# Recommender kernel: one table's rows of every second tile fetched by SyncE, row by row, and output stores issued by ScalarE

### What does this kernel compute?

```python
h = relu(dense @ W0 + b0)               # 13 -> 512
h = relu(h @ W1 + b1)                   # 512 -> 256
b_mlp_out = h @ W2 + b2                 # 256 -> 128
emb = tables[n][emb_indices[n]]         # for each of 26 tables: [2048, 128]
T = concat([b_mlp_out[:, None, :], emb], axis=1)    # [2048, 27, 128]
Z = einsum('bnd,bmd->bnm', T, T)
Z_flat = Z[:, row, col]                 # the 351 pairs above the diagonal
out = concat([b_mlp_out, Z_flat], axis=1) @ Wp + bp # [2048, 512]
```

### What was edited?

In every second tile (slot 1) the rows of the last table (number 25) are no longer gathered by GpSimd. SyncE loads 32 row addresses at a time into registers and issues one DMA of 512 bytes for each of the 128 rows. VectorE computes these addresses for all eight odd tiles ahead of the loop, with four operations on 26 partitions. TensorE waits for these rows as well before the last group of an odd tile. ScalarE issues the output stores instead of SyncE.

```diff
+    BY_ROW = TABLES - 1
+    ROW_SLOT = SLOTS - 1
+    LOAD = 32
+    flat_tables = tables.rearrange("t v d -> (t v d)").rearrange("(a n) -> a n", a=1)
+    def pool_tables(s, k):
+        return [n for n in group_tables(k) if (s, n) != (ROW_SLOT, BY_ROW)]
...
 # SyncE
             with sp.Fori(0, STEPS) as i:
-                for s in range(SLOTS):
-                    sp.wait_ge(out_copied, SLOTS * i + s + 2)
-                    sp.dma_start(out_rows[bass.ds(SLOTS * i + s, 1), :, :].rearrange("a p n -> (a p) n"),
-                                 out_sb[s][:, :]).then_inc(stored[s], 16)
-                    sp.wait_ge(stored[s], 16 * (i + 1))
-                    sp.sem_inc(out_sb_free, 1)
+                sp.wait_ge(near_step, 4)
+                sp.wait_ge(idx_ready[ROW_SLOT], i + 1)
+                for first in range(0, P, LOAD):
+                    _, starts = nc.values_load_multi_w_load_instructions(
+                        near_idx[BY_ROW:BY_ROW + 1, bass.ds(i, 1), first:first + LOAD].rearrange("a b p -> a (b p)"),
+                        engines=[mybir.EngineType.SP], min_val=0, max_val=TABLES * VOCAB * D - D,
+                        skip_runtime_bounds_check_because="clamped to its table's rows by VectorE")
+                    for p, start in enumerate(starts):
+                        sp.dma_start(rows[ROW_SLOT][first + p:first + p + 1, BY_ROW, :],
+                                     flat_tables[:, bass.ds(start, D)]).then_inc(near_gathered, 16)
...
 # GpSimd
-                    for n in range(TABLES):
+                    for n in [n for k in range(GROUPS) for n in pool_tables(s, k)]:
                         pool.indirect_dma_start(
...
 # TensorE
-                        pe.wait_ge(gathered[s][k], 16 * len(group_tables(k)) * (i + 1))
+                        pe.wait_ge(gathered[s][k], 16 * len(pool_tables(s, k)) * (i + 1))
+                        if len(pool_tables(s, k)) < len(group_tables(k)):
+                            pe.wait_ge(near_gathered, 16 * P * (i + 1))
...
 # ScalarE
-                    act.wait_ge(out_sb_free, SLOTS * i + s + 1)
+                    act.wait_ge(stored[s], 16 * (i + 1))
                     act.activation(out_sb[s][:, :], out_ps[:, :], ACT.Copy).then_inc(out_copied, 1)
+                    act.wait_ge(out_copied, SLOTS * i + s + 2)
+                    act.dma_start(out_rows[bass.ds(SLOTS * i + s, 1), :, :].rearrange("a p n -> (a p) n"),
+                                  out_sb[s][:, :]).then_inc(stored[s], 16)
+            for s in range(SLOTS):
+                act.wait_ge(stored[s], 16 * (STEPS + 1))
...
 # VectorE, ahead of the loop
+            odd = raw_idx[:, :, ROW_SLOT:TILES:SLOTS].rearrange("n p j -> n j p")
+            dve.tensor_scalar(near_clamped[:, :, :], odd, float(VOCAB - 1), float(-VOCAB), ALU.min, ALU.max)\
+                .then_inc(near_step, 1)
+            dve.wait_ge(near_step, 1)
+            dve.tensor_scalar(near_wrapped[:, :, :], near_clamped[:, :, :], 0.0, float(VOCAB), ALU.is_lt, ALU.mult)\
+                .then_inc(near_step, 1)
+            dve.wait_ge(near_step, 2)
+            dve.scalar_tensor_tensor(out=near_wrapped[:, :, :], in0=near_clamped[:, :, :], scalar=float(BY_ROW * VOCAB),
+                                     in1=near_wrapped[:, :, :], op0=ALU.add, op1=ALU.add).then_inc(near_step, 1)
+            dve.wait_ge(near_step, 3)
+            dve.tensor_scalar(near_idx[:, :, :], near_wrapped[:, :, :], float(D), None, ALU.mult).then_inc(near_step, 1)
```

More of the change, by code:

```diff
@@ L76, in recommender_kernel @@
         idx = [sb(f"idx{s}", [P, TABLES], i32) for s in range(SLOTS)]
+        near_clamped = sb("near_clamped", [TABLES, STEPS, P])
+        near_wrapped = sb("near_wrapped", [TABLES, STEPS, P])
+        near_idx = sb("near_idx", [TABLES, STEPS, P], i32)
         dense_sb = sb("dense_sb", [P, TILES, FEATURES])
@@ L121, in recommender_kernel @@
         gather_begun = sem("gather_begun")
+        near_step = sem("near_step")
+        near_gathered = sem("near_gathered")
         gathered = [[sem(f"gathered{s}_{k}") for k in range(GROUPS)] for s in range(SLOTS)]
@@ L138, in recommender_kernel @@
         out_copied = sem("out_copied")
-        out_sb_free = sem("out_sb_free")
         stored = slot_sems("stored")
@@ L293, in _ @@
                 act.sem_inc(first, 1)
-            act.sem_inc(out_sb_free, SLOTS)
+            for s in range(SLOTS):
+                act.sem_inc(stored[s], 16)
             act.wait_ge(idx_loaded, 16)
```

### Where does the old version spend its time?

The page is one execution under the profiler, slowest core; times in us unless marked ns, Lnnn a source line. Parts: engine busy times, 40 slices in busy tenths (PEclk is TensorE's granted clock), DMA queues, the critical chain, the costliest instruction groups (busy, mean ns, idle before and its releaser), DMA issues.

```text
span 542.9 us, 11498 instructions
## 1 busy us (share of the span) xinstructions
PE 339.6 (63%) x4960; PEld 212.2 (39%) x4960; DVE 96.2 (18%) x117; ACT 124.2 (23%) x182; POOL 394.0 (73%) x423
## 2 busy tenths in 40 slices
PE   2395648972697628966388745667258761787426
PEld 2263333641455314543245524244144531445213
DVE  3021111111211211211112111202012120211111
ACT  3231201412132301322113221322112221131211
POOL 4777777777777777777777777777777777777750
PEclk9767765686767756776577665978556895667857
DMA  6333433333343333434334343333434334343330
GB/s 154 67 54 54 74 56 71 52 56 70 51 72 53 72 54 50 72 52 71 54 65 61 51 72 52 72 53 57 66 55 69 52 72 53 52 72 52 72 47 19
DMA packets 17915, 33.57 MB, mean 62 GB/s; under 512 B 7788, under 2 KB 8684, under 8 KB 17882
## 3 DMA queue, kind: packets, MB, share of 16 engines
q0 software_dynamic: 13312, 27.29, 34.1%
q1 hardware_dynamic: 3191, 5.39, 2.9%
q10 hardware_dynamic: 1404, 0.79, 0.6%
HBM read 29.25 MB, written 4.19 MB: 62 GB/s over the span
## 4 chain that ended last, share of the span: by engine, by line
POOL 71%; issue 24%; PE 2%; DMA 1%; DVE 1%; ACT 0%; POOLq 0%
POOL rows L192 71%; DMA rows<-in_L_rec_emb_tables_dram,idx 1%; DMA raw_idx<-in_r_emb_indices_dram 1%; PE gram_ps L264 1%; PE out_ps L276 1%; PE trans_ps L255 0%; DVE vecT L392 0%; DVE prod L403 0%; POOLq L55 0%; ACT pairs L344 0%; POOLq L186 0%; ACT vecT L334 0%; PE pair_ps L271 0%; ACT out_sb L348 0%; DVE pairT L405 0%
## 5 line engine op out<-in xcount | busy, mean ns | idle before, releaser
L192 POOL DMA_INDIRECT rows<-in_L_rec_emb_tables_dram,idx x416 | 393.1, 945 | 131.4 <-issue 126.5
L255 PE MATMUL trans_ps<-ident,rows 128*128 128x128 f32 x416 | 94.1, 367 | 127.0 <-DMA rows<-in_L_rec_emb_tables_dram,idx 111.2
L255 PEld LDWEIGHTS trans_ps<-ident,rows 128*128 128x128 f32 x416 | 62.2, 184 | 173.9 <-issue 93.5
L392 DVE COPY vecT<-trans_ps 128x512 f32<-128x512 f32 (+1 forms) x56 | 61.3, 1095 | 317.0 <-PE trans_ps L255 317.0
L334 ACT ACTIVATE vecT<-trans_ps 128x512 f32<-128x512 f32 (+1 forms) x56 | 61.9, 1105 | 145.2 <-PE trans_ps L255 145.0
L276 PE MATMUL out_ps<-wp_pair,pairT 117*128 117x512 f32 (+1 forms) x96 | 68.7, 874 | 10.4 <-DVE pairT L405 10.4
L264 PE MATMUL gram_ps<-vecT 128*27 128x27 f32 x4096 | 61.1, 220 | 19.6 <-ACT vecT L334 6.8
L264 PEld LDWEIGHTS gram_ps<-vecT 128*27 128x27 f32 x4096 | 55.3, 132 | 29.4 <-issue 18.0
L226 PE MATMUL mlp_ps<-features,w_sb 14*128 14x256 f32 x64 | 31.6, 586 | 15.1 <-DMA wp_pair<-in_L_rec_Wp_dram 8.3
L230 PE MATMUL mlp_ps<-h,w_sb 128*128 128x256 f32 x128 | 41.1, 479 | 0.0
L276 PEld LDWEIGHTS out_ps<-wp_pair,pairT 117*128 117x128 f32 (+1 forms) x96 | 23.5, 260 | 38.6 <-issue 24.9
(11 more groups left out here) (36 smaller groups left out, 80.5 us busy)
## 6 DMA issues: line engine op xcount, KB each, us to landing
rows<-in_L_rec_emb_tables_dram,idx POOLq DMA_INDIRECT x416, 3.4
out_dram<-out_sb SPq DMA_DIRECT2D x16, 256.0 KB, 2.4
w_sb<-in_L_rec_W_dram ACTq DMA_DIRECT2D x1, 512.0 KB
wp_pair<-in_L_rec_Wp_dram SPq DMA_DIRECT2D x14, 26.0 KB
wp_mlp<-in_L_rec_Wp_dram SPq DMA_DIRECT2D x1, 256.0 KB
raw_idx<-in_r_emb_indices_dram SPq DMA_DIRECT2D x1, 208.0 KB
w_sb<-in_L_rec_W_dram ACTq DMA_DIRECT2D x1, 128.0 KB
wp_pair<-in_L_rec_Wp_dram SPq DMA_DIRECT2D x6, 18.0 KB
```

What stands on the lines that cost most here:

```text
L192: pool.indirect_dma_start(out=rows[s][:, n, :], out_offset=None, in_=table_rows, in_offset=bass.IndirectOffsetOnAxis(ap=idx[s][:, n:n + 1] ...
L255: mm = pe.transpose(trans_ps[g % 2][:, n % GROUP, :], rows[s][:, n, :], ident[:, :])
L392: dve.tensor_copy(vecT[s][:, :, 1 + GROUP * k:1 + GROUP * k + m].rearrange("d b n -> d n b"), trans_ps[0][:, 0:m, :]).then_inc(copied_dve, 1)
```

### How fast was the old version?

| what | value |
|---|---|
| time, median of 3 runs | 544.44 us (544.42 to 546.26) |
| profiled execution, span of the trace | 542.9 us |
| busy: PE / PEld | 339.6 us (63%) / 212.2 us (39%) |
| busy: DVE / ACT | 96.2 us (18%) / 124.2 us (23%) |
| busy: POOL | 394.0 us (73%), 423 instructions |
| chain that ended last: POOL / issue / PE | 71% / 24% / 2% |
| store of an output tile, median from issue to landing | 2.4 us |
| start of the last tile's last transposes | 528.39 us |

### What was expected?

The prediction took GpSimd's 416 gathers, one per 1.25 us, as the bound. Eight fewer take off 10.0 us: 544.4 − 10.0 = 534.4 us, with SyncE's loop hidden; forecast 534.5 us, range 532 to 590.

### Faster or slower?

The kernel now needs 0.57% more time.

The changed kernel takes 547.9 us (median; 547.12 to 549.62), the kernel before 544.41 us in the same comparison: a ratio of 1.0057, 95% interval 1.004 to 1.0075. It is slower by 0.6%, although GpSimd issues eight gathers fewer.

What follows compares the result with a forecast made beforehand.

Steps and rivals of the forecast that it cites:

- GpSimd's gathers bound the kernel before: GpSimd's 416 gathers, one per 1.25 us, set the time; in steady state GpSimd does not wait for data.
- SyncE's row fetches would hide: SyncE's loop in odd tiles, 42 to 56 us for 128 rows plus unpriced register loads, fits under GpSimd's 63.7 us.
- the hidden case: SyncE's loop stays hidden under GpSimd's 63.7 us a step, giving 534.5 us; held likelier, chance of faster 0.58.
- The slower case that the prediction named: Slow register loads, 0.15 us each, make SyncE's loop 69 us a step, ending at 589 us; chance of slower 0.37.
- The limit of 58 us: SyncE's issue and loading per two-tile step may take up to about 58 us and still hide under GpSimd's 63.7 us.
- The gain itself: Eight gathers fewer on GpSimd, 8 × 1.25 = 10.0 us off the time.
- ScalarE has room for the stores: The output stores move to ScalarE, which has slack; no time was added for them.
- VectorE's address operations would cost nothing: The new VectorE operations fall while TensorE still waits for SyncE's opening loads, until 23.8 us; no time added.

### Why was the prediction wrong?

- **That GpSimd's gathers bound the kernel before, and that fewer of them shorten it, was right.** In the changed kernel GpSimd's last gather starts at 516.0 us instead of 525.0 us, and with SyncE's row fetches replaced by one DMA a step the kernel took 535.92 us instead of 544.69 us.
- **The step that failed is the claim that SyncE's row fetches would hide.** The prediction allowed SyncE about 58 us a step for register loads and 128 row issues, estimated 0.33 to 0.44 us a row (42 to 56 us), had no price for the register loads, and held the hidden case likelier. Measured: a row about 0.41 us, 52 us in all, and four register loads of 2.13 us, 8.5 us: 60.5 us a step. The rows came out in the upper part of their range, and the loads, which the sum had no term for, put it over the limit. When each step made one register load and used its 32 addresses four times, with all 1024 row DMAs kept, the kernel took 537.4 instead of 547.9 us, and the chain ran over GpSimd again. That took 13.9 us off SyncE's step, 6.4 us of it three loads and the rest address instructions and gaps, so what the loads alone decide is not shown by a run; by the sum, a step without three of them would be 54.1 us.
- **The main cause of the loss is SyncE's serial chain.** It starts at 24.1 us, since SyncE first issues its 43 opening loads; seven steps of 63.7 us and a last one of 60.5 us follow, (342.44 − 278.98) = 63.5 us in the step shown in the profile after; its last row is issued at 530.2 us. Landing, 1.3 us, and the tail, 14.6 us, end the span at 546.1 us. The last two-table transposes begin at 531.55 us, 3.2 us later than before, and the span is 3.2 us longer: all of the loss is there. Both halves of this were moved on the chip. With the start 10.3 us earlier and the same loop, the time fell by 7.2 us, to where GpSimd's bound and SyncE's meet; with eight loads of 16 registers a step instead of four of 32, SyncE's last row came 12.2 us later and the kernel took 562.0 us in one run, 1.7 us of which are a tail whose last six projections ran at a mean granted clock of 0.63 instead of 1.00.
- **The slower case that the prediction named, SyncE as the new bound, is what happened, with other sizes.** Its sum adds SyncE's start, eight steps, round trips, landing and tail; with the measured 60.5 us and a round trip of 3.2 us it gives 24.1 + 8 × 60.5 + 7 × 3.2 + 1.3 + 14.6 = 546.4 us, the measured span within 0.3 us. The prediction had assumed 0.15 us a register, 0.36 us a row and 4 us of round trip; they were 0.067, 0.41 and 3.2 us.
- **Equal step lengths do not hide a late start.** The prediction put its limit as hiding under GpSimd's 63.7 us a step. SyncE's step, 63.7 us with its round trip, is no longer than GpSimd's 51 gathers, and yet it set the end: it began its first step 17 us after GpSimd began, and with equal periods the lag stayed. TensorE found the gathers there and waited for SyncE's rows in all eight steps, 92.6 us together, about 12 us each. The limit of 58 us does hold the start, though the prediction does not say so: its sum for the slower case, set to 534.4 us, gives (534.4 − 23.8 − 28 − 2.4 − 14.5)/8 = 58.2 us.
- **The gain itself was mis-sized: 8.8 us, not 10.0.** The path to the end goes over the last tile's last full group of four tables, not over its last gather, so seven of the eight removed gathers count. In the kernel before, the rows of the last gather landed only about 0.1 us ahead of the copy that its group waited for. With the row DMAs replaced by one DMA of 128 rows a step and the address operations left out, the kernel took 535.92 us, 8.8 us less than before.
- **That ScalarE has room for the stores was right.** Moved alone, they gave 545.27 against 544.49 us, a ratio of 1.0005 (0.9989 to 1.0022).
- **That VectorE's address operations would cost nothing was not quite right.** They are over by 17.5 us, and TensorE waits for SyncE's opening loads until 25.1 us, so TensorE does not wait for them. But they lengthen two of GpSimd's first gathers by 1.1 us together, which did not show here since SyncE set the end. It can show where GpSimd binds: with one register load a step two gathers were longer by 1.3 us together, and the time was 537.4 us, where without the address operations and the one-row DMAs it was 535.92 us. How these 1.5 us split was not tried.

### What carries over to other kernels?

When work moves to an idle queue, price every instruction of its loop, the register loads and the address arithmetic too, and then add start, steps and round trips up to the last item: equal step lengths do not hide a late start. Count the gain on the item that the tail really waits for, which need not be the last one issued.

### What did the runs show of the hardware?

**Register loads from SBUF.** A load of 32 registers took 2.131 us and one of 16 took 1.185 us: 59 ns a register and 0.24 us on top, from these two sizes. In the Trainium skill, "Runtime: NRT & Kernel Launch", section "Instruction fetch mechanics", a load of registers from HBM is put at about 200 ns a register even in bulk; an estimate from that figure is 26 us a step for 128 registers. The loads here, which read SBUF, took 8.5 us a step.

**One-row DMAs with a register address.** The three instructions of a row take 287 ns; with the gaps between them, and those beside the register loads, SyncE issues a row about every 0.41 us. One of the three, the ALU_OP, comes once for each address and not for each DMA: with 32 addresses and one load a step instead of 128 and four, it ran 256 times instead of 1024, and a step of 128 rows took 46.6 us instead of 60.5 us. 1024 one-row DMAs next to the gathers left the gathers' median at 944 ns in the changed kernel (945 before).

**Address arithmetic on VectorE next to gathers.** In the changed kernel's timeline two early gathers are long, and they run beside the four address operations:

```profile
13.90 0.88 DVE L410 TENSOR_SCALAR near_clamped<-raw_idx 26x1024 f32<-26x1024 int32 x1
14.30 1.33 POOL L209 DMA_INDIRECT rows<-in_L_rec_emb_tables_dram,idx  x1 [0.30 <-issue]
14.82 0.68 DVE L413 TENSOR_SCALAR near_wrapped<-near_clamped 26x1024 f32<-26x1024 f32 x1
...
15.54 1.21 DVE L416 SCALAR_TENSOR_TENSOR near_wrapped<-near_clamped,near_wrapped 26x1024 f32<-26x1024 f32 x1
15.94 1.66 POOL L209 DMA_INDIRECT rows<-in_L_rec_emb_tables_dram,idx  x1 [0.30 <-issue]
...
16.78 0.68 DVE L419 TENSOR_SCALAR near_idx<-near_wrapped 26x1024 int32<-26x1024 f32 x1
```

They take 1.33 and 1.66 us instead of 0.945 us; without these operations no gather but the first was over 1.0 us. In the Trainium skill, "SBUF — State Buffer", section "Who interferes with whom", `tensor_scalar` is among the operations that can take the port pair which VectorE and GpSimd share, and the one that comes second is blocked for the whole instruction. The trace agrees in that only these gathers, and the first with 1.10 us, are over 1.0 us, these two by 0.4 and 0.7 us more than the others; which of the four operations held up which gather was not separated. With the operations moved ahead, so that they ran from 7.8 us on, the first two gathers were the long ones, 2.99 and 1.52 us; the first of them had begun 1.1 us before the operations, so that run does not show that the one that comes first goes on unhindered.
